# Two mixture-of-experts layers on one core: the order of work around routing, and the last sums taken in PSUM

**Trace summary.** One profiled execution on the slowest core, in us unless ns is written; L12 is line 12 of the kernel. 1 busy time (PEld: TensorE's weight loads), 2 busy tenths in 40 slices (PEclk: granted clock), 3 DMA queues, 4 the chain that ended last, 5 costly groups with the idle time before them and its releaser, 6 DMA issues.

```text
span 342.7 us, 5292 instructions
## 1 busy us (share of the span) xinstructions
PE 274.3 (80%) x1553; PEld 192.5 (56%) x1553; DVE 191.2 (56%) x525; ACT 121.5 (35%) x339; POOL 93.7 (27%) x124
## 2 busy tenths in 40 slices
PE   0105478989999999999883999997896799999950
PEld 0004256667777777767652777665553466666630
DVE  2899874823333333333379877876585254444346
ACT  2472364022222111111144678986531133332110
POOL 3000430070444444322000000102103626664410
PEclk9999789899999999999998589999999899999996
DMA  6999992030121111111610000000301202222156
GB/s 211 428 429 421 427 386 99 0 94 17 56 68 61 63 61 61 48 37 47 219 43 0 1 2 3 2 0 2 125 0 28 79 18 92 94 92 78 57 177 217
DMA packets 9697, 37.22 MB, mean 109 GB/s; under 512 B 2752, under 2 KB 3776, under 8 KB 8384
## 3 DMA queue, kind: packets, MB, share of 16 engines
q1 hardware_dynamic: 4464, 24.70, 18.1%
q0 software_dynamic: 4224, 12.06, 10.5%
q10 hardware_dynamic: 976, 0.02, 0.2%
HBM read 28.66 MB, written 8.13 MB: 107 GB/s over the span
## 4 chain that ended last, share of the span: by engine, by line
PE 63%; DVE 16%; issue 7%; POOL 5%; DMA 5%; ACT 3%; SPq 0%; POOLq 0%; DVEq 0%; ACTq 0%
PE score L733 22%; PE bank L752 13%; PE bank L899 5%; PE score L888 5%; PE bank L741 3%; PE score L790 3%; POOL yd L407 3%; PE bank L763 2%; DMA x<-in_x 2%; PE bank L911 2%; DVE tmp L956 2%; DMA tmp<-yd 2%; PE score L693 2%; PE bank L921 1%; POOL rows L399 1%
## 5 line engine op out<-in xcount | busy, mean ns | idle before, releaser
L733 PE MATMUL score<-W,tmp 128*128 x232 | 79.8, 480 | 0.4 <-issue 0.4
L752 PE MATMUL bank<-W,tmp 128*128 (+1 forms) x240 | 60.9, 385 | 0.4 <-DVE x L1351 0.3
L1341 DVE COPY tmp<-bank 128x384 f32<-128x384 f32 (+1 forms) x38 | 18.8, 494 | 70.3 <-PE bank L741 70.2
L407 POOL DMA_INDIRECT yd<-tmp,goes_to x38 | 37.5, 988 | 73.4 <-DVE tmp L1347 73.4
L733 PEld LDWEIGHTS score<-W,tmp 128*128 128x128 f32 x232 | 41.1, 190 | 19.6 <-issue 7.7
L399 POOL DMA_INDIRECT rows<-xn,comes_from x38 | 37.9, 997 | 45.6 <-DVE goes_to L1277 34.7
L752 PEld LDWEIGHTS bank<-W,tmp 128*128 128x128 f32 x240 | 42.5, 193 | 4.8 <-issue 0.8
L532 ACT ACTIVATE tmp<-score 128x341 f32<-128x341 f32 (+1 forms) x30 | 13.1, 437 | 59.0 <-PE score L733 59.0
L597 ACT ACTIVATE tmp<-score,negmax 128x256 f32<-128x256 f32 x64 | 29.7, 492 | 5.6 <-DVE negmax L1431 5.0
L525 ACT ACTIVATE tmp<-bank 128x256 f32<-128x256 f32 x38 | 14.6, 384 | 44.6 <-PE bank L763 44.6
L741 PEld LDWEIGHTS bank<-ident,tmp 128*128 128x128 f32 x120 | 15.9, 142 | 20.9 <-issue 8.8
(11 more groups left out here) (181 smaller groups left out, 383.8 us busy)
## 6 DMA issues: line engine op xcount, KB each, us to landing
W<-in_w SPq DMA_DIRECT2D x4, 2132.0 KB, 22.0
W<-in_w SPq DMA_DIRECT2D x4, 1408.0 KB, 38.5
tmp<-yd SPq DMA_DIRECT2D x8, 512.0 KB, 5.6
xn<-rows POOLq DMA_DIRECT2D x4, 512.0 KB, 3.4
W<-in_w SPq DMA_DIRECT2D x1, 1066.0 KB, 10.6
ctx_t<-in_ctx_t SPq DMA_DIRECT2D x2, 512.0 KB, 5.9
x<-in_x SPq DMA_DIRECT2D x2, 512.0 KB, 8.2
ctx_n<-in_ctx_n SPq DMA_DIRECT2D x1, 1024.0 KB, 30.5
```

The lines of the kernel that those rows point to most:

```text
L407: g.indirect_dma_start(out=l.yd, out_offset=bass.IndirectOffsetOnAxis(ap=goes_to[:, j:j + 1], axis=0), in_=yrow[j % RING], in_offset=None) ...
L733: last = mm(ps[bank][:, 0:n], tokens, cols(w, k * l.per_kb + at, n), start=(k == 0), stop=(k == KB - 1))
L752: last = mm(bank, hT[t % 2][:, c, :], cols(w, l.down + c * D, D), start=(c == 0), stop=(c == C - 1))
L1341: v.tensor_copy(hT[t % 2][:, 0:l.chunks, :].rearrange("p c t -> p (c t)"), ps[5][:, 0:l.chunks * P]).then_inc(l.hT_by_dve, 1)
```

**Old kernel.**

| what | value |
| --- | --- |
| device time, median of three (lowest to highest) | 344.93 us (343.74 to 345.28) |
| time of the profiled execution | 344.44 us |
| span of the profiled execution | 342.7 us |
| busy: TensorE products / VectorE / ScalarE / GpSimd | 274.3 / 191.2 / 121.5 / 93.7 us |
| chain that ended last: TensorE / VectorE / issue / GpSimd / DMA / ScalarE | 63% / 16% / 7% / 5% / 5% / 3% |
| granted TensorE clock, mean over the span | 0.95 |

**Task.**

```python
x = x + tanh(g_xattn[0]) * L0_xattn(_layernorm(x), ctx)       # blockwise fp8 product with ctx
x = x + tanh(g_ffn[0])   * L0_ffn(_layernorm(x), ...)         # layer 0: 8 experts, top 2, hidden 341, gates on the result
x = x + tanh(g_xattn[1]) * L1_xattn(_layernorm(x), ctx, ctx)  # softmax attention, 8 heads
x = x + tanh(g_ffn[1])   * L1_ffn(_layernorm(x), ...)         # layer 1: 8 experts, top 2, hidden 224, gates on the input
```

```python
routed_in  = xf[token_idx] * top_scores_sorted[:, None]       # layer 1
h          = silu(ragged_dot(routed_in, w1, counts)) * ragged_dot(routed_in, w3, counts)
routed_out = ragged_dot(h, w2, counts)
out        = silu(xf @ sw1) * (xf @ sw3) @ sw2
out        = out.at[token_idx].add(routed_out)
```

**Patch.** On GpSimd all gates are split ahead of the first gather:

```diff
                 store_rows(l)
+                if l.gated_input:
+                    split_gates(l)
                 pool.wait_ge(l.slots_ready, 2)
                 pool.wait_ge(l.rows_stored, 32)
-                for t in range(l.early, l.early + 2):
-                    gather(l, t)
-                if l.gated_input:
-                    split_gates(l)
-                for t in range(l.early + 2, l.early + AHEAD):
+                for t in range(l.early, l.early + AHEAD):
                     gather(l, t)
```

On TensorE, layer 0 inverts behind the next up-projection, and the inversion waits for the one-hot columns in two halves:

```diff
-                        pe.wait_ge(l.place_onehot, m + 1)
-                        last = mm(ps[6][:, 3 * P:3 * P + ROUTED], where[:, m, :],
-                                  what[:, m, :] if l.gated_input else in_tile[:, m, :],
+                        if m % NT == 0:
+                            pe.wait_ge(l.place_onehot, m // NT + 1)
+                        last = mm(ps[6][:, 3 * P:3 * P + ROUTED], where[:, m, :], what[:, m, :],
                                   start=(m == 0), stop=(m == TOPK * NT - 1))
...
-                    if t == l.invert_at:
+                    if t == l.invert_at and l.gated_input:
                         invert()
                     if t + 2 > l.early:
                         transpose_x(t + 2)
                     up(t + 1, after_t)
+                    if t == l.invert_at and not l.gated_input:
+                        invert()
```

On VectorE the columns are written by two instructions, in both layers with the pair numbers in `what`; `hidden_at` and `add_at` of layer 0 become (10, 15, 21) and (24,); `split_to_slots` moves from ahead of the remaining `hidden` and `add_shared` to behind them:

```diff
-                if l.gated_input:
-                    mark(last)
-                    rest()
-                    last = tt(what, in_tile, pair_no..., ALU.mult)
-                last.then_inc(l.parts_ready, 1)
+                mark(last)
+                rest()
+                tt(what, in_tile, pair_no..., ALU.mult).then_inc(l.parts_ready, 1)
...
-                for m in range(TOPK * NT):
-                    (one tensor_scalar for each column block of 128)
+                for k in range(TOPK):
+                    m = slice(k * NT, (k + 1) * NT)
+                    tt(where[:, m, :], place_no[:, :].unsqueeze(1).to_broadcast([P, NT, P]),
+                       place_of[:, m].unsqueeze(2).to_broadcast([P, NT, P]), ALU.is_equal).then_inc(l.place_onehot, 1)
+                    between()
```

Between layer 0 and attention VectorE's order becomes:

```diff
-                late_product(L[0], 3)
                 prepare(2)
+                late_product(L[0], 3)
                 add_late(L[0], 2)
                 prepare(3)
...
-            normalise(3, row_of, q_normed, range(4))
+            normalise(3, row_of, q_normed, range(2))
             add_late(L[0], L[0].late - 1)
+            maximum(0)
+            maximum(1)
+            normalise(3, row_of, q_normed, range(2, 4))
             prepare(4)
-            maximum(0)
-            prepare(5)
-            maximum(1)
-            prepare(6)
             maximum(2)
             drain(0)
+            prepare(5)
+            prepare(6)
+            maximum(3)
             prepare(7)
```

(`maximum(3)` stood before inside the following `rstd`.) At the end TensorE sums each token's two results, and VectorE adds the sum to x:

```diff
             mixture(L[1])
+            for n in range(4):
+                for _ in range(5):
+                    tr(ps[n][:, 0:P], ident[:, :], ident[:, :])
+            for i in range(NT):
+                pe.wait_ge(L[1].y_loaded[i // 2], 16)
+                if i == 4:
+                    pe.wait_ge(L[1].late_added, L[1].late)
+                for k in range(TOPK):
+                    last = mm(ps[i][:, 0:D], ident[:, :], pairs[:, i, k, :], start=(k == 0), stop=(k == TOPK - 1))
+                last.then_inc(pairs_summed, 1)
...
             for i in range(NT):
-                receive(L[1], i).then_inc(x_final, 1)
+                dve.wait_ge(pairs_summed, i + 1)
+                v.scalar_tensor_tensor(x[:, i, :], ps[i][:, 0:D], L[1].tg, x[:, i, :], ALU.mult, ALU.add
+                                       ).then_inc(x_final, 1)
```

More of the change, by code:

```diff
@@ L212, in build @@
         more_pairs = sb("more_pairs", [P, 1], I32)
-        pair_f = gate_left[:, :]
         place_of, pos = rank[:, 0, :].bitcast(F32), tile_of[:, :].bitcast(I32)
@@ L250, in build @@
             sem(n) for n in ("var_ready", "sqrt_ready", "rstd_ready", "xn_ready"))
+        pairs_summed = sem("pairs_summed")
         x_final, out_stored = sem("x_final"), sem("out_stored")
         L = [Layer(0, A["h0"], sem, W0, xnd[0], yd[0], tg[:, 2:3], False, 4, 0, 2,
-                   (10, 15, 22), (23,)),
+                   (10, 15, 21), (24,)),
              Layer(1, A["h1"], sem, W1, xnd[1], yd[1], tg[:, 3:4], True, 6, 1, 4,
@@ L361, in _ @@
             steps.mark(g.tensor_copy(pair_no[:, :], pair))
-            steps.mark(g.tensor_copy(pair_f, pair))
             steps.mark(g.tensor_copy(place_no[:, :], places))
@@ L1241, in place @@
                           tiles_of.unsqueeze(2).to_broadcast([P, TOPK * NT, ROUTED]), ALU.is_equal)
-                if l.gated_input:
-                    mark(last)
-                    rest()
-                    last = tt(what, in_tile, pair_no[:, :].unsqueeze(2).to_broadcast([P, TOPK * NT, ROUTED]), ALU.mult)
-                last.then_inc(l.parts_ready, 1)
+                mark(last)
+                rest()
+                tt(what, in_tile, pair_no[:, :].unsqueeze(2).to_broadcast([P, TOPK * NT, ROUTED]), ALU.mult
+                   ).then_inc(l.parts_ready, 1)
                 between()
                 settle()
-                for m in range(TOPK * NT):
[L1250 to L1257, removed]
+                for k in range(TOPK):
[3 more added lines that the diff above has]
+                    between()
                 mark(tt(cmp[:, :, :], row(9).unsqueeze(1).to_broadcast([P, ROUTED, E]),
@@ L1367, in mixture @@
                 place(l, between)
-                if l.gated_input:
-                    split_to_slots(l)
                 def step(t):
@@ L1390, in mixture @@
                 if l.gated_input:
+                    split_to_slots(l)
                     slot_gates(l)
@@ L1463, in _ @@
                 prepare(1)
+                prepare(2)
                 late_product(L[0], 3)
-                prepare(2)
                 add_late(L[0], 2)
@@ L1475, in _ @@
             rstd(1.0 / CH, 3, slice(0, 4))
-            normalise(3, row_of, q_normed, range(4))
+            normalise(3, row_of, q_normed, range(2))
             add_late(L[0], L[0].late - 1)
+            maximum(0)
+            maximum(1)
+            normalise(3, row_of, q_normed, range(2, 4))
             prepare(4)
-            maximum(0)
-            prepare(5)
-            maximum(1)
-            prepare(6)
             maximum(2)
             drain(0)
+            prepare(5)
+            prepare(6)
+            maximum(3)
             prepare(7)
             def among_waits(n):
-                if n == 1:
-                    maximum(3)
                 if n == 4:
@@ L1522, in _ @@
             mixture(L[1])
+            dve.wait_ge(L[1].shared_added, L[1].early)
+            dve.wait_ge(L[1].late_added, L[1].late)
             for i in range(NT):
-                receive(L[1], i).then_inc(x_final, 1)
+                dve.wait_ge(pairs_summed, i + 1)
+                v.scalar_tensor_tensor(x[:, i, :], ps[i][:, 0:D], L[1].tg, x[:, i, :], ALU.mult, ALU.add
+                                       ).then_inc(x_final, 1)
 def _pack(w1, w3, w2):
```

**Forecast.** The prediction took TensorE to bound the kernel almost everywhere. Gains of 5.3, 2, 1.5 and 2 us sum to 10.8 us, nearly all on the path: 344.9 - 10.8 = 334.1 us, range 328.0 to 340.0.

**After the run.** The edit saved 1.2% of the run time.

The changed kernel takes 340.75 us (median of 20 runs, 338.05 to 344.32) where the kernel before takes 344.49 us (20 runs). The ratio is 0.988, with a 95% interval of 0.985 to 0.990; it compares undisturbed runs alone and so differs a little from the ratio of the medians. The kernel is faster by 4.2 us (3.3 to 5.1), where 10.8 us were forecast; 340.75 lies 0.75 us above the range.

A forecast was written before the change was run, and what follows sets the result against it.

The forecast's parts named there:

- Layer 1, forecast 5.3 us: Layer 1's routing: gates split before the gathers and hidden tile first nearly end TensorE's 4.81 us wait and lower clock; 5.3 us.
- A rest of the wait: Layer 1's routing: some waiting stays, since split gates and first gathered rows are needed before the first routed tile; unsized.
- Layer 0, forecast 2 us: Layer 0's routing: the next up-projection ahead of the inversion fills TensorE's wait; the gathers limit the gain to 2 us.
- Start of attention, forecast 1.5 us: Start of attention: taking the first maximum ahead of two normalised tiles and one prepared tile gives 1.5 us.
- the postponed work delays later maxima: Start of attention: the condition under which the 1.5 us from the earlier first maximum would not come; no chance given.
- The end, forecast 2 us: Last sums: TensorE takes 0.57 us a token tile where VectorE takes about 1 us; gain 2 us.
- the twenty transposes: Ahead of the last sums: transposes filling TensorE, estimated to cost about 1 us of what the sums gain.
- the swap of one late product with a prepared tile: Start of attention: claimed to give nothing, as a later addition still waits for TensorE.
- eight products: Layer 0's routing: the up-projection after the one-hot columns, read as taking 4.23 us for eight products at the lower clock.

**Why the prediction was wrong.**

The kernel became faster, as forecast, but by 4.2 us (ratio 0.988, 0.985 to 0.990) and not by 10.8 us; the measured 340.75 us lies above the range of 328 to 340. The main cause of the measured gain is the new gate order in layer 1: alone, in the kernel before, it makes it 3.1 us faster (2.0 to 4.1). The new orders of both layers together, without the rest, give 4.0 us (2.6 to 5.2), as much as the whole change. Four gains were forecast, 5.3, 2, 1.5 and 2 us. The timed runs give 3.1 us for the first alone and 0.8 us for the second alone; the other two add nothing that the timed runs can tell, and by the traces they are about 0 and a loss of 0.5 us.

- **Layer 1, forecast 5.3 us: the mechanism was right, the size too large.** The forecast was that splitting the gates ahead of the gathers, and making the hidden tile ahead of the spreading, takes away TensorE's wait of 4.81 us and the lower clock behind it. That wait went. From the last attention addition to the last scatter, three profiles with the old order took 89.2 to 90.9 us, seven with the new one 84.6 to 86.3 us: 4.8 us between the means. Two things took back part of it. A rest of the wait was foreseen, and 1.4 to 1.8 us for the second gathered tile stayed in six of the seven; but in four of the seven the clock was at the lower level for 3.4 us behind it: these four took 86.1 us in the mean, the other three 84.7. And 0.8 us is lost right behind: from the last scatter to the load of the results the old order took 2.9 to 3.3 us, the new one 3.1 to 4.8 us. The load follows the landing of that scatter by 0.23 us in all ten profiles, so it is the landing that takes longer. Along with it goes a hole on TensorE that shows no releaser (0.64 to 0.70 us with the old order, none in one profile and 1.1 to 2.3 us in six with the new). The hole is there without the new sums (1.69 us) and with layer 1's order alone (2.14 us), so neither the sums nor layer 0 makes it; what does, and why the scatter lands later, was not settled.
- **Layer 0, forecast 2 us: the mechanism was right, but 0.8 us was timed, and part of the price was the clock of one execution.** The forecast was that an up-projection ahead of the inversion fills TensorE's wait, with the lower clock behind it. With layer 0's part alone the kernel is 0.8 us faster (2.0 faster to 0.4 slower). The first routed tile came 3.0 us earlier than in the profile that the forecast was read from. But 1.6 us of that was the clock of that one execution: in a second profile of the same kernel the up-projection behind the inversion took 2.54 us instead of 4.23 us, and the first routed tile started at 73.2 and not 74.8. Against that, the lead is 1.4 us. By the load of layer 0's results it is larger again in the traces: 161.1 to 162.4 us in seven profiles with the new order, 163.9 to 165.0 in three with the old, 2.6 us between the means. Why the timed runs keep only 0.8 us of it is open. The Trainium skill's page "TensorE: Matmul & The Clock Gate", Part 1, says that the number of slow products at a kernel's start differs between executions of one kernel. The two profiles show such a difference inside the kernel, with 3.4 us and none at the lower clock in layer 0's routing.
- **Start of attention, forecast 1.5 us: this step failed, on the condition that the prediction itself named, that "the postponed work delays later maxima".** The first maximum did come 1.4 us earlier behind the load of layer 0's results, and the lead held up to the fifth scores, which ended 30.1 us behind that load instead of 31.5 to 31.6. But the VectorE work pushed back (two tiles' normalisation, four prepared tiles) then stood ahead of the fifth maximum: it started 32.7 us behind the load with the new order (four profiles) and 31.6 with the old (five), so a lead of 1.4 us had become a lag of 1.1. The sixth maximum came at 36.7 to 37.6 us with the new order and at 36.5 to 37.6 with the old. From the load to the last attention addition the old order took 72.1 to 73.2 us in five profiles, the new one 72.2 to 73.2 us in four; the eight of these with 17.1 us at the lower clock took 72.5 to 73.2 and 72.2 to 73.2 us. Moving the fourth maximum and a copy, for which TensorE waited 0.96 us, ahead of two prepared tiles removed that wait and still gained nothing in the timed runs (ratio 0.990): the fifth maximum then started at 33.7 us, behind the same work.
- **The end, forecast 2 us: this step failed, with a mis-sized term.** The forecast was that TensorE sums a token tile's two results in 0.57 us where VectorE needs about 1 us. It took a row of four in the trace as four products in 1.13 us. That row counts an f32 product twice: the loop behind it makes two products for each tile. A token tile's two products take 0.87 us (eight tiles in 6.9 us), nearly as long as VectorE's two additions at about 1 us; over eight tiles the 0.30 us between come to 2.4 us, more than the gain forecast. TensorE is then the one that VectorE waits for. From the load of the results to the last addition the whole change takes 11.4 us. VectorE alone takes 10.7 to 10.9 us in four profiles, and 11.3 us in two where TensorE's last shared tiles ran 3.4 us at the lower clock behind a hole of 2.1 us. Without the twenty transposes, which end 0.8 us after the results could have been used, the sums on TensorE take 10.9 us, at the same clock. The Trainium skill's page "FP8 and Floating Point Precision", TensorE Precision Notes, says that true FP32 takes four passes through the array; an estimate from it, four times 256 columns at 2.4 GHz, is 0.43 us a product, and the trace agrees with 0.43.

That the swap of one late product with a prepared tile gives nothing was right, by the trace: from the load of layer 0's results to the first attention scores both kernels take 15.75 us. The twenty transposes were named as a cost, and that was right; they were sized at 1 us without a row behind it and cost 0.5 us in the traces. The "eight products" that the forecast saw in layer 0's up-projection of 4.23 us are eight rows of four products too, which changed no term there.

**What to carry to other kernels.**

Before a wait is priced from one profile, find out how much of it is the clock of that execution: profile the kernel twice, or price the wait at the full clock. Where an engine has little idle time over a stretch, as VectorE at the start of attention here, taking one of its operations earlier can merely move the wait to a later one: follow the postponed work to the first operation that it holds up. Count operations from the program's loops and not from the rows of a trace, which can hold two rows for one product. And compare the releaser that a row names with the condition in the program: here one row named the later of two events 0.03 us apart, and the program had needed the other.

**What the runs showed of the hardware.**

- One f32 product of 128 by 256 stands in the trace as two rows and takes 0.43 us at the full clock; four token tiles, eight products, are sixteen rows.
- The clock granted to one and the same kernel differs between executions: 3.4 / 13.7 / 3.4 us at the lower level (1.2 of 2.4 GHz) in layer 0's routing, attention and layer 1's routing in one profile, 0 / 17.1 / 10.2 us in another. In all ten profiles TensorE ran 13.6 to 17.1 us of attention at the lower level; from 178 to 202 us in the second profile before, which holds that stretch, it was busy for 18.4 of 24 us.
- The last scatter by GpSimd in layer 1 landed 2.7 to 3.1 us behind its start in three profiles with the old gate order and 2.9 to 4.5 us behind it in seven with the new. In six of these seven it comes together with a longer hole on TensorE; its cause stays open.
